# The channel product of a spectral layer, two units of rows at a time in smaller matmul tiles

## What was changed

For two units at once, `channels(m)` now issues sixteen tiles of 32 x 32 (layers 1 and 2), eight tiles of 32 x 64 (layer 0) or, in layer 3, the same eight tiles of 64 x 64 as before. It is issued at every even unit, directly ahead of the `finish` of that unit, and signals `c_ps` once for the two units. So that the tiles fit, the units of layers 1 and 2 interleave rows, and the image groups sit in other partitions: `finish` picks other rows and sides, the raw inputs are loaded in 8 transfers where it was 16, and the forward transform over the width of layer 2 uses 32-column tiles with two weight tables (two more tables are loaded at the start). The last two folds of GpSimd now wait until VectorE has done its two. The table that spreads the first layer's weights is half as wide. The diff, without the tables and the other declarations:

```diff
@@ -259,10 +264,17 @@
         def bank8(i):
             return ps[:, i, :].rearrange("p (h w) -> p h w", h=8)
 
-        def xcols(c, i):
-
-            o, k = divmod(c, 8)
-            return x[:, o * OCT:(o + 1) * OCT].rearrange("p (h i w) -> p i h w", h=HW, i=2)[:, i, 8 * k:8 * k + 8, :]
+        def unit_rows(l, n):
+
+            pair = x[:, 2048 * (n // 2):2048 * (n // 2) + 2048]
+            if l in SIXTEENTHS:
+                return pair.rearrange("p (r k f) -> p k r f", k=2, f=128)[:, n % 2]
+            return pair.rearrange("p (k r f) -> p k r f", k=2, f=128)[:, n % 2]
+
+        def z_rows(l, n):
+
+            first = 16 * (n % 4 // 2)
+            return [first + (2 * h + n % 2 if l in SIXTEENTHS else 8 * (n % 2) + h) for h in range(8)]
 
 
         POOL_SPREADS = {n: i + 1 for i, n in enumerate((0, 1, 2, 3, 4, 5, 6, 7, 10, 11, 12, 13, 14, 8, 9))}
...
@@ -335,11 +347,10 @@
             eng.wait_ge(xr_zeroed, 1)
             for q in range(4):
                 for o in range(OCTS):
-                    for half in range(2):
-                        first = 12 + 6 * (1 - half) if q // 2 else 6 * half
-                        src = t["x"][o, first:first + 6, :].rearrange("r (m k f) -> r k m f", k=2, f=512)[:, q % 2]
-                        dst = xr[32 * q + 6 * half:32 * q + 6 * half + 6, 2048 * o:2048 * o + 2048]
-                        eng.dma_start(dst.rearrange("p (m f) -> p m f", f=512), src).then_inc(xr_loaded, 16)
+                    first = 12 * (q // 2)
+                    src = t["x"][o, first:first + 12, :].rearrange("r (m k f) -> r k m f", k=2, f=512)[:, q % 2]
+                    dst = xr[32 * q:32 * q + 12, 2048 * o:2048 * o + 2048]
+                    eng.dma_start(dst.rearrange("p (m f) -> p m f", f=512), src).then_inc(xr_loaded, 16)
 
         def lift_step(n):
 
...
@@ -370,7 +381,7 @@
         def load_v(eng, l, qd, m):
 
             o, jl, i, jh = qd // 2, qd % 2, m // 2, m % 2
-            p0 = 8 * jh + (4 * o + 2 * i + jl if l else 4 * i + 2 * o + jl)
+            p0 = 8 * jh + (4 * o + 2 * i if l else 4 * i + 2 * o) + (jl ^ i if l in SIXTEENTHS else jl)
             src = S[p0:p0 + 113:16, :].rearrange("p (a f) -> p a f", a=5)
             c0 = (4 * o + 2 * i + jl) * VI
             eng.dma_start(V[64 * jh:64 * jh + KR, c0:c0 + VI], src).then_inc(v_loaded[qd], 16)
...
@@ -779,6 +790,9 @@
             pool.wait_ge(gated, 1)
             def fold(l, quarters):
                 for u, q in quarters:
+                    if (u, q) == POOL_FOLDS[12]:
+
+                        pool.wait_ge(halves_dve, l * 2)
                     half_sums(pool, nc.gpsimd, l, u, q, halves_sb)
 
             pool.wait_ge(quads_loaded, 32)
...
@@ -821,7 +835,8 @@
             for i, (rows, n) in enumerate(((slice(0, 128), 128), (slice(128, 256), 128), (slice(256, 320), 64))):
                 sp.dma_start(stages0[i][0:n, :], t["sw"][0, rows]).then_inc(staged0[i], 16)
             load_raw(sp)
-            for dst, name in ((back_h, "t_back_h"), (back_w, "t_back_w"), (over_w, "t_over_w"), (over_h, "t_over_h")):
+            for dst, name in ((back_h, "t_back_h"), (back_w, "t_back_w"), (over_w, "t_over_w"), (over_h, "t_over_h"),
+                              (over_w_crossed, "t_over_w_crossed"), (over_h_split, "t_over_h_split")):
                 sp.dma_start(dst, t[name]).then_inc(consts, 16)
             for l in range(LAYERS):
 
...
@@ -947,10 +960,18 @@
                         for c in range(2):
                             o = bank(Y_RING[n % 4])[:, 160 * c:160 * c + 160].rearrange("p (x v m) -> p x v m", x=2, v=2)
                             for odd in range(2):
-                                for p in range(0, 128, 64):
-                                    c0 = odd * 2048 + (2 * k + c) * 128
-                                    m = mm(o[p:p + 64, :, odd], T[u % 2][:, c0 + p // 64:c0 + 128:2], over_w[:, 80 * odd:80 * odd + 80],
-                                           start=True, stop=True)
+                                c0 = odd * 2048 + (2 * k + c) * 128
+                                for e in range(2):
+                                    if l == 2:
+
+                                        for b, w in enumerate((over_w, over_w_crossed)):
+                                            p = 64 * e + 32 * b
+                                            m = mm(o[p:p + 32, :, odd], T[u % 2][:, c0 + 2 * b + e:c0 + 128:4],
+                                                   w[:, 80 * odd:80 * odd + 80], start=True, stop=True)
+                                    else:
+                                        p = 64 * e
+                                        m = mm(o[p:p + 64, :, odd], T[u % 2][:, c0 + e:c0 + 128:2], over_w[:, 80 * odd:80 * odd + 80],
+                                               start=True, stop=True)
                         m.then_inc(y_ps, 1)
 
 
...
@@ -968,7 +989,7 @@
                             for p in range(0, M, 64):
                                 c0 = ((4 * k + c) * 2 + ri) * MODES * G + tt * 128 + p
                                 m = mm(bank(F2_RING[n % 4])[p:p + 64, 2 * KR * c:2 * KR * c + 2 * KR], Y[:, c0:c0 + 64],
-                                       over_h[:, 2 * KR * ri:2 * KR * ri + 2 * KR], start=ri == 0, stop=ri == 1)
+                                       (over_h_split if l == 2 else over_h)[:, 2 * KR * ri:2 * KR * ri + 2 * KR], start=ri == 0, stop=ri == 1)
                     m.then_inc(f2_ps, 1)
 
 
...
@@ -1019,40 +1040,50 @@
                                    start=True, stop=True)
                     m.then_inc(z_ps, 1)
 
-                def channels(n):
-
-                    for i in range(2):
-                        for a in range(2):
+                def channels(m):
+
+                    for k in range(2):
+                        n = 2 * m + k
+                        for i in range(2):
+                            o = bank8(OUT_PAIRS[n % 3] + i)
                             if l == 0:
-                                rows, cols = slice(64 * i, 64 * i + 64), slice(64 * a, 64 * a + 64)
-                                m = mm(bank8(OUT_PAIRS[n % 3] + i)[cols], cw_raw[rows, 128 * (n % 2) + 64 * a:128 * (n % 2) + 64 * a + 64],
-                                       xr[rows, 512 * (n // 2):512 * (n // 2) + 512].rearrange("p (h w) -> p h w", h=8),
-                                       start=True, stop=False)
+                                rows = slice(64 * i + 32 * k, 64 * i + 32 * k + 32)
+                                for a in range(2):
+                                    cols = slice(64 * a, 64 * a + 64)
+                                    ins = mm(o[cols], cw_raw[rows, cols],
+                                             xr[rows, 512 * m:512 * m + 512].rearrange("p (h w) -> p h w", h=8),
+                                             start=True, stop=False)
                                 continue
-                            rows, cols = (slice(64 * b, 64 * b + 64) for b in (a, a ^ i))
-                            m = mm(bank8(OUT_PAIRS[n % 3] + i)[cols], cw[rows, rows], xcols(n, i)[rows],
-                                   start=True, stop=False)
-                    m.then_inc(c_ps, 1)
+                            src = unit_rows(l, n)[:, :, HW * i:HW * i + HW]
+                            if l in SIXTEENTHS:
+                                for g in range(J):
+                                    rows, cols = (slice(32 * b, 32 * b + 32) for b in (g, g ^ (i + 2 * k)))
+                                    ins = mm(o[cols], cw[rows, rows], src[rows], start=True, stop=False)
+                                continue
+                            for a in range(2):
+                                rows, cols = (slice(64 * b, 64 * b + 64) for b in (a, a ^ i))
+                                ins = mm(o[cols], cw[rows, rows], src[rows], start=True, stop=False)
+                    ins.then_inc(c_ps, 1)
 
                 def finish(n):
 
                     if n % 4 == 0:
                         pe.wait_ge(z_sb, 2 * (16 * l + n + 4))
 
-                    pe.wait_ge(c_ps, l * 16 + n + 1)
-                    for h in range(8):
-                        z0 = 8 * (n % 4) + h
+                    pe.wait_ge(c_ps, l * 8 + n // 2 + 1)
+                    for h, z0 in enumerate(z_rows(l, n)):
                         for a in range(2):
                             for i in range(2):
                                 q, cols = slice(64 * i, 64 * i + 64), slice(64 * a, 64 * a + 64)
-                                m = mm(bank(OUT_PAIRS[n % 3] + i)[cols, 64 * h:64 * h + 64], z_row(n // 4, a ^ i, z0)[q], back_w[q, q],
+                                side = a ^ (i if l in SIDE_SWAP else n % 2 if l == 1 else 0)
+                                m = mm(bank(OUT_PAIRS[n % 3] + i)[cols, 64 * h:64 * h + 64], z_row(n // 4, side, z0)[q], back_w[q, q],
                                        start=False, stop=h == 7)
```

(40 more changed lines are left out.)

## The computation

```python
# x: (128, 64, 64, 3), per core 16 images; width 32, 20 x 20 modes kept
x = coords @ fc0_w + fc0_b; x = transpose(x, (0, 3, 1, 2))
for sw, cw, cb in four_layers:                 # l = 0, 1, 2, 3
    x_ft = rfft2(x, norm='ortho')[:, :, :20, :20]
    out = einsum('bixy,ioxy->boxy', x_ft, sw)
    x1 = irfft2(out placed in zeros, s=(64, 64), norm='ortho')
    x2 = einsum('bchw,oc->bohw', x, cw) + cb    # the channel product, 32 x 32
    x = gelu(x1 + x2)
h = (gelu(transpose(x) @ fc1_w + fc1_b) @ fc2_w + fc2_b)[..., 0]   # (128, 64, 64)
h = layernorm(h + attention_like(h)); h = layernorm(h + mixture(h))
```

## The kernel as it stood

| what | value |
|---|---|
| time, median of 3 runs | 479.34 us (479.0 to 480.99) |
| profiled execution, span of its slowest core | 475.9 us (cores 469.4 to 475.9) |
| PE busy | 422.7 us, 89% |
| DVE / ACT / POOL busy | 268.8 / 198.2 / 210.9 us |
| share of PE in the chain that ended last | 64% |
| `finish` matmuls (L1048) | 4096, 78.4 us, 13% of the chain |
| `channels` matmuls, layers 1 to 3 (L1033) | 384, 51.9 us, 8% of the chain |
| `back_over_h` matmuls (L1018) | 512, 48.7 us, 6% of the chain |
| granted TensorE clock, mean of this core | 0.964 |

### One profiled run, no edit

The page is one execution under the profiler, slowest core; times in us unless marked ns, Lnnn a source line. Parts: engine busy times, 40 slices in busy tenths (PEclk is TensorE's granted clock), DMA queues, the critical chain, the costliest instruction groups (busy, mean ns, idle before and its releaser), DMA issues.

```text
span 475.9 us, 20084 instructions; the slowest of 8 cores (469.4 to 475.9 us)
## 1 busy us (share of the span) xinstructions
PE 422.7 (89%) x9361; PEld 297.2 (62%) x9361; DVE 268.8 (56%) x446; ACT 198.2 (42%) x289; POOL 210.9 (44%) x119
## 2 busy tenths in 40 slices
PE   5698899989989987999899999988988887969992
PEld 2564588989746677995567889736861112436571
DVE  3363669766565869274669756564510005874567
ACT  0260345770114465510244770113458885514531
POOL 1757079965634995746179965200000004330021
PEclk9689999999999999999999999999999999879988
DMA  8522300010350000104300010161000000000000
GB/s 178 119 72 86 112 5 5 11 30 3 86 168 5 4 10 3 32 6 128 124 4 4 10 30 4 30 215 65 4 4 1 1 3 0 0 0 1 1 0 23
DMA packets 10547, 18.88 MB, mean 40 GB/s; under 512 B 4536, under 2 KB 6112, under 8 KB 10336
## 3 DMA queue, kind: packets, MB, share of 16 engines
q1 hardware_dynamic: 7984, 16.22, 11.6%
q10 hardware_dynamic: 2384, 1.36, 1.3%
q0 software_dynamic: 96, 0.02, 0.2%
HBM read 10.78 MB, written 0.26 MB: 23 GB/s over the span
## 4 chain that ended last, share of the span: by engine, by line
PE 64%; DVE 16%; DMA 6%; issue 5%; ACT 5%; SPq 2%; ACTq 1%; DVEq 0%
PE ps L1048 13%; PE ps L970 8%; PE ps L1033 8%; PE ps L1018 6%; PE ps L952 6%; PE ps L1002 5%; ACT arena L1170 4%; PE ps L1098 4%; DVE arena L1260 4%; DMA modes<-modes 3%; PE ps L1028 2%; DVE arena L1188 2%; DVE arena L307 2%; SPq L376 2%; DMA arena<-fc_w 2%
## 5 line engine op out<-in xcount | busy, mean ns | idle before, releaser
L1163 ACT ACTIVATE arena<-ps,arena 128x1024 f32<-128x1024 f32 x64 | 71.3, 1115 | 124.5 <-PE ps L1048 124.5
L1260 DVE STREAM_TRANSPOSE arena<-ps 128x512 f32<-128x512 f32 x128 | 82.8, 692 | 68.5 <-PE ps L1018 68.3
L307 POOL TENSOR_TENSOR modes<-arena 128x1024 f32<-128x1024 f32 x36 | 86.7, 2449 | 46.8 <-ACT arena L1163 44.6
L1048 PEld LDWEIGHTS ps<-arena 64*64 64x64 f32 x4096 | 79.9, 135 | 35.1 <-issue 29.2
L1048 PE MATMUL ps<-arena 64*64 64x64 f32 x4096 | 78.4, 220 | 7.6 <-issue 5.2
L952 PE MATMUL ps<-arena 128*64 128x80 f32 x1536 | 56.8, 237 | 6.7 <-DVE arena L1188 5.7
L952 PEld LDWEIGHTS ps<-arena 128*64 128x64 f32 x1536 | 55.5, 141 | 7.7 <-DVE arena L1188 6.2
L1018 PE MATMUL ps<-modes,arena 40*64 40x320 f32 x512 | 48.7, 436 | 5.1 <-DMA modes<-modes 2.9
L1148 ACT ACTIVATE modes<-ps 128x320 f32<-128x320 f32 x96 | 45.7, 482 | 15.7 <-PE ps L952 10.2
L1033 PE MATMUL ps<-arena 64*64 64x512 f32 x384 | 51.9, 590 | 0.0
L363 POOL TENSOR_TENSOR arena<-arena 128x1024 f32<-128x1024 f32 (+1 forms) x30 | 43.0, 1463 | 15.6 <-DMA arena<-sw 9.4
(11 more groups left out here) (162 smaller groups left out, 499.3 us busy)
## 6 DMA issues: line engine op xcount, KB each, us to landing
modes<-modes SPq DMA_DIRECT2D x56, 100.0 KB
arena<-sw SPq DMA_DIRECT2D x8, 640.0 KB, 5.1
arena<-tail_w SPq DMA_DIRECT2D x1, 1804.5 KB, 8.2
arena<-sw SPq DMA_DIRECT2D x4, 320.0 KB, 4.0
modes<-modes ACTq DMA_DIRECT2D x8, 100.0 KB
arena<-x SPq DMA_DIRECT2D x16, 48.0 KB
arena<-x ACTq DMA_DIRECT2D x2, 192.0 KB, 5.3
arena<-x SPq DMA_DIRECT2D x2, 192.0 KB, 7.4
```

Of the source, the lines that this page charges most:

```text
L307: ops.tensor_tensor(fold_buffer(u, q).rearrange("p (h w) -> p h w", w=32), src[:, 0], src[:, 1], ALU.subtract if odd else ALU.add).then_in ...
L1048: m = mm(bank(OUT_PAIRS[n % 3] + i)[cols, 64 * h:64 * h + 64], z_row(n // 4, a ^ i, z0)[q], back_w[q, q], start=False, stop=h == 7)
L1163: nc.scalar.activation(dst, src, ACT.Gelu, bias=cb if l else cb_raw[:, 0:1]).then_inc(x_ready, 2)
L1260: nc.vector.transpose(z_place(half, jh, jl, oh), bank(z_banks(n)[jh])).then_inc(z_sb, 1)
```

## Timing with the edit

The edit cost 5.5% of the run time.

The kernel became slower: 505.56 us median (504.09 to 507.54, 4 runs) against 479.36 us (479.0 to 480.99, 4 runs), a ratio of 1.0554 with a 95% interval of 1.0507 to 1.0602. Every one of its cores is slower, by 23.6 us on the mean of the eight spans of the profiled executions (472.5 and 496.2 us).

What follows compares the result with a forecast made beforehand. TensorE was taken as the bound where the change acts, with VectorE close behind. 479.3 + 4.9 (layer 3) - 1.5 (boundaries), less some slack, gave 482.0 us, range 476.5 to 485.5.

Steps and rivals of the forecast that it cites:

- The narrow tiles of layer 2's forward transform: Layer 2's forward transform over the width: narrower tiles cost perhaps 0.3 us, and the shorter start saves as much.
- The saving in layers 0 to 2: Last stages of layers 0 to 2: a pair costs 4.81 us against 4.70; units without VectorE's wait save about 1.1 us a layer.
- some slack: Unsized amount taken off the sum 479.3 + 4.9 - 1.5 to reach about 482 us.
- The step on VectorE: Odd units, layers 0 to 2: TensorE needs only 1.49 us, but VectorE holds the unit at about 2.16 us.
- the even unit: Even units, layers 0 to 2: each costs the earlier unit's 2.35 us plus a drain of 0.3 us.
- The drain itself: Ahead of finish in even units: waiting for products issued directly before it costs an estimated 0.3 us.
- Layer 3: Layer 3's last stage: no saving on channels, a pair takes 5.67 us against 4.70, +4.9 us over the stage.
- The boundaries: Three layer boundaries: VectorE's folds, starting earlier and partly without GpSimd, give about 0.5 us each, -1.5 us.

## Afterwards

### Why the prediction was wrong

It gave 482.0 us, with 485.5 at most; 505.56 was measured, 26.2 us over the kernel before. The direction was right; the size was off by a factor of ten (2.7 us forecast). Two causes make up nearly all of the loss. A layer's last stage is `back_over_h`, the channel products and `finish` of its 16 units. Gathering the products of two units in every even unit cost 14.1 us in the four last stages, as the mean of the cores shows: the odd units wait for VectorE's transposes, and every `finish` of an even unit waits for the products just ahead of it. And layer 2's forward transform in 32-column tiles, which the new row order needs, took 29.0 us for 21.1, as TensorE ran out of instructions.

**The narrow tiles of layer 2's forward transform** were put at 0.3 us, as if twice the instructions cost next to nothing; it is the largest miss in any one stage. Four tiles of 32 columns at once did stream fast, 2.45 us for 64 matmuls. But twice the instructions are needed, and TensorE got them only in blocks of 64 matmuls 3.45 to 3.73 us apart, so it idled about 1.1 us at each of eight blocks (8.8 us that the profile calls issue). The transform went from 21.1 to 29.0 us. With this stage's tiles alone put back to 64 columns it took 19.0 us, and the kernel 494.5 us, 1.024 of the kernel before where the change has 1.0554. That the gaps belong to the supply of instructions and not to the tiles is shown by streaming 120 columns for 80 in the same tiles: 8.6 us more of streaming made the stage only 1.3 us longer, as the gaps shrank from 1.1 to between 0.2 and 0.6 us. It is borne out by the place of such gaps: in all eight profiled kernels, the one of before included, all 651 such idle times of over 0.25 us in the layers come at one place of a period of 256 records of matmuls and weight loads. By the Trainium skill's "Runtime: NRT & Kernel Launch", section "Instruction fetch mechanics", an engine fetches its instructions in blocks of 16 KiB, 256 instructions, by a DMA queue of its own, and the cost of passing from one to the next is mostly hidden. The trace agrees with the block: 128 records with their weight loads are 256, and the transfers of the instruction queue are 16 KB. It does not agree that it is hidden, at 1.1 us for each block here. The queue was not short of bandwidth: each transfer began 1.0 to 1.3 us after one block had begun and 2.2 to 2.5 us before the next did, with the DMA engines nearly idle. Why the next one did not begin sooner is not shown.

**The saving in layers 0 to 2** was put at 1.1 us a layer; it was a loss of 2.3, 2.3 and 3.3 us. Of the 3.3 us of saving the forecast's sum took in only 0.7, as "some slack" (479.3 + 4.9 - 1.5 is 482.7); with all of it the forecast would have been about 479.4 us, and part of its right direction is owed to that. The step on VectorE held: the odd unit, without products, needs 1.49 us of TensorE but waits for the two transposes, forecast at 2.16 us and measured at 2.26. With the same 64 x 64 tiles as before and only the order changed to pairs, so that no `finish` waited for products just issued, a pair of units took 5.51 us for 4.70 and the four last stages 16.5 us more (one run). What was mis-sized is the even unit: 2.65 us forecast, 3.05 measured. The forecast had taken the 2.35 us of a unit of before and added 0.3 us for a drain, TensorE's wait for the end of the products that `finish` needs. `finish` started 1.34 us after the products and not 1.16, the products 0.70 us after `back_over_h` and not 0.54, and `finish` itself took 1.01 us before the next unit and not 0.95. The drain itself was sized well for the old tiles: issuing the 64 x 64 products directly ahead of `finish`, one unit at a time, cost 0.28 us there (0.3 forecast). The other 0.2 us between products and `finish` came only with the 32 x 32 tiles, and so did 0.12 of the 0.16 us ahead of the products (64 x 64 products started 0.58 us after a `back_over_h` that had waited for VectorE). The Trainium skill's "TensorEngine Tiling (Array Packing)", section "Key Properties", says that a change of tiling mode drains TensorE, and the last stages of layers 1 and 2 now change mode twice a pair; the rows agree with such a cost but were not made to separate it from the sixteen tiles' own 1.16 us for 1.04.

**A limit not seen at all**: in layers 1 and 2 a pair needs 8 matmuls of `back_over_h`, 16 of the products and 64 of `finish`, 88 for 80 before. At the pace of the narrow transform, 64 in about 3.5 us, that is an estimated 4.8 us, over the 4.70 us that two units of before took; at the fastest four blocks in a row (3.3 us each) it is 4.6. So even without VectorE's wait there was little to gain. With VectorE's transposes halved in layers 1 to 3, its wait fell from 10.3 to 3.9 us a core, the wait for instructions ahead of `finish` rose from 5.5 to 10.0 us, and the three stages gained 4.7 us together where 9 were expected. A pair without either wait took 4.68 us there, no less than before. Layer 2's forward transform, untouched, took 1.7 us more in that execution, and the kernel's time fell by 1.2 us (504.4, one run).

**Layer 3** was put at +4.9 us and cost 6.2: the mechanism was right, that it saves nothing on its 64 x 64 tiles and pays both VectorE's wait and the drain. Pairs alone cost it 4.4 us; the rest, 1.8 us, is about seven drains of 0.28, one for each even unit after the first.

**The boundaries** were put at -1.5 us by letting VectorE fold without GpSimd beside it. A fold of VectorE takes 1.21 us alone and up to 3.42 us beside GpSimd's. With GpSimd's last two held back those took 2.4 us each, where the first of them had taken 3.4. At the boundary to layer 2 VectorE's second fold then ran alone in 1.21 us on all eight cores, but at the other two it still met an earlier one of GpSimd's and took 3.4 us (on one core 1.21 at the last): 4.70 us for the two and not 5.15 at the last boundary. Layer 3's transform became 0.5 us shorter. Layer 1's was 1.2 us longer on the mean, but it lies anywhere between 19.8 and 22.2 us on the cores of the kernel before. With layer 2's tiles wide again the three transforms took 20.7, 19.0 and 19.6 us for 20.5, 21.1 and 20.2 before, 2.5 us less in all, so nothing speaks against the -1.5. The wait of GpSimd was not run by itself.

**Not explained**: 1.2 us of waiting ahead of layer 1's last stage, which was there in all three profiled kernels with narrow tiles in layer 2 (6.8 to 6.9 us) and in none of the five others (5.7), though these tiles come later; and 1.0 us at the start, whose length varies by 9 us between the cores of one execution. Layer 1's 1.2 us, above, needs no cause of its own: in two other kernels with the narrow tiles that transform took 20.6 and 20.2 us.

### What to carry to other kernels

Splitting matmuls into more, smaller tiles that run at once saves columns but not instructions: count the instructions of a stage against the pace at which they were seen to come over several blocks (here 64 matmuls of 32-bit data in about 3.5 us, 3.3 at the fastest), and not only the columns. Before work is gathered into every second step of a loop, look at the shortest round trip through the other engines (here `back_over_h`, two transposes, 2.2 us): a step that is made shorter than it does not get faster, and the longer one pays in full. Products that are consumed under a semaphore belong one step ahead of their consumer; directly ahead of it, each costs a drain (0.28 us here, and with it the unit took 2.73 us for 2.35).

### What was not expected of the hardware

- TensorE idled after each 64 matmuls of 128 x 32 tiles with 80 columns, 1.1 us after 2.45 us of work, with the DMA engines nearly free (one transfer of 16 KB a block). Idle times of this kind came at one place of every 256 records of matmuls and weight loads in every profiled kernel, the one of before included.
- Two column tiles with 64-column weights and 40 columns of data took 30.7 ns a record; with 80 columns 36 ns. Halving the columns saved a seventh of the time of a record.
- Four column tiles of 32 took 19 ns a record with 80 columns and 27.5 ns (3.52 us for 128) with 120.
- The same fold on VectorE took 1.21 us alone and 3.42 us with GpSimd at work on another, whose own went from 2.4 to 3.4 us.
